# Second attention: which engine's queue issues the moves of Q's parts into the stack

**Profile.** How to read it: one execution, slowest core, us unless ns; L and a number is a source line. 1 busy time by engine, 2 the same in 40 slices (tenths; PEclk the granted TensorE clock), 3 DMA queues, 4 the chain that set the end, 5 groups by cost and what they waited for, 6 DMA issues and landing times.

```text
span 452.9 us, 7780 instructions
## 1 busy us (share of the span) xinstructions
PE 375.2 (83%) x2922; PEld 257.4 (57%) x2930; DVE 297.8 (66%) x601; ACT 220.7 (49%) x446; POOL 165.2 (36%) x254
## 2 busy tenths in 40 slices
PE   4840964999998799899989999998989898959853
PEld 3710712768666465667766766776657554636432
DVE  7220285896458756968887796878788655576550
ACT  2610000650384177487657747765845685604630
POOL 1760000230243145363626455462703444713630
PEclk9975565999999899999999999999999998996986
DMA  7699900009096596948668493938661092390010
GB/s 239 82 113 262 224 1 13 1 18 123 4 146 89 61 116 80 123 58 98 95 94 103 53 165 53 123 63 129 78 75 50 5 141 55 49 139 2 3 46 23
DMA packets 34360, 38.46 MB, mean 85 GB/s; under 512 B 6988, under 2 KB 29900, under 8 KB 34324
## 3 DMA queue, kind: packets, MB, share of 16 engines
q1 hardware_dynamic: 31268, 28.80, 45.8%
q0 software_dynamic: 3056, 9.18, 11.0%
HBM read 9.35 MB, written 2.10 MB: 25 GB/s over the span
## 4 chain that ended last, share of the span: by engine, by line
PE 58%; DVE 19%; DMA 8%; issue 5%; ACT 4%; SPq 4%; POOL 0%; ACTq 0%; DVEq 0%; POOLq 0%
PE side L987 13%; PE weighed L1194 9%; PE scoreT L1156 6%; PE side L1108 6%; PE score L1126 5%; PE side L976 5%; PE scoreT L976 4%; DMA w_bout<-bout_in 4%; DVE nmaxB L787 4%; SPq L252 3%; PE scoreT L1174 3%; PE score L1142 3%; DVE invA L839 3%; DVE nmaxA L787 2%; DMA QB<-partB 2%
## 5 line engine op out<-in xcount | busy, mean ns | idle before, releaser
L474 ACT ACTIVATE prob<-scoreT 128x512 f32<-128x512 f32 x224 | 131.0, 599 | 125.7 <-PE scoreT L1174 68.9
L787 DVE TENSOR_REDUCE nmaxA<-score 128x2 f32<-128x512 f32 x128 | 85.8, 685 | 65.7 <-PE score L1126 64.7
L787 DVE TENSOR_REDUCE nmaxB<-score 128x2 f32<-128x512 f32 (+1 forms) x96 | 65.2, 684 | 25.3 <-PE score L1142 24.3
L338 POOL TENSOR_SCALAR_AFFINE_SELECT prob<-prob 128x256 f32<-128x256 f32 (+1 forms) x96 | 45.9, 485 | 83.3 <-ACT prob L474 82.0
L1126 PE MATMUL score<-KA,QA 96*128 96x256 bf16 x256 | 51.6, 286 | 9.9 <-DVE nmaxA L787 6.4
L1156 PE MATMUL scoreT<-QA,KA 98*128 98x256 bf16 x256 | 49.3, 276 | 6.7 <-DMA QA<-shiftA 4.0
L987 PE MATMUL side<-oA,w2qk 128*128 128x256 f32 x128 | 35.3, 402 | 9.8 <-DVE oA L869 9.6
L1142 PE MATMUL score<-KB,QB 96*128 96x128 bf16 (+1 forms) x256 | 38.6, 254 | 3.0 <-DMA QB<-partB 1.9
L987 PE MATMUL side<-x,w_wqk 128*128 128x256 f32 x128 | 35.6, 413 | 6.5 <-DMA x<-xT_in 6.5
L1156 PEld LDWEIGHTS scoreT<-QA,KA 98*128 98x128 bf16 x256 | 21.9, 98 | 32.1 <-issue 14.9
L1174 PE MATMUL scoreT<-QB,KB 98*128 98x256 bf16 (+1 forms) x256 | 37.9, 253 | 2.1 <-ACT prob L474 1.7
(11 more groups left out here) (175 smaller groups left out, 608.5 us busy)
## 6 DMA issues: line engine op xcount, KB each, us to landing
KA<-partA SPq DMA_DIRECT2D x40, 128.0 KB, 7.0
QA<-partA SPq DMA_DIRECT2D x40, 128.0 KB, 7.0
KB<-partB SPq DMA_DIRECT2D x40, 128.0 KB, 5.4
QB<-partB SPq DMA_DIRECT2D x40, 128.0 KB, 5.8
x<-xT_in POOLq DMA_DIRECT2D x8, 256.0 KB, 15.4
xres<-xo_in POOLq DMA_DIRECT2D x6, 256.0 KB, 7.9
y_out_dram<-ybuf POOLq DMA_DIRECT2D x5, 256.0 KB, 6.0
QA<-partA POOLq DMA_DIRECT2D x8, 128.0 KB, 5.5
```

The costliest lines, as they stand in the source:

```text
L338: pool.affine_select(out=block, in_=block, compare_op=ALU.is_ge, fill=0.0, base=0, pattern=[[0, 2 if i < 4 else 4], [1, P]], channel_multi ...
L474: act.activation(prob[unit % 2][:, at:at + 2 * S], scoreT[k % 2][:], ACT.Exp, scale=SCALE).then_inc(t_exp[n], 1)
L787: dve.tensor_reduce(to, score[k % 2][:].rearrange("p (h s) -> p h s", s=cols), AX.X, ALU.max, negate=True).then_inc(s_max[n], 1)
```

**Starting point.**

- median of three: 454.4 us (452.9 to 454.89)
- profiled execution: its own time, its span: 454.71 us, 452.9 us
- busy share: PE, PE weight load, VectorE, ScalarE, GpSimd: 83%, 57%, 66%, 49%, 36%
- chain that ended last: PE, VectorE, DMA, issue, ScalarE, SyncE's issuing: 58%, 19%, 8%, 5%, 4%, 4%
- mean granted TensorE clock, share of full speed: 0.92
- DMA queues: hardware, software: 28.80 MB (45.8%), 9.18 MB (11.0%)

**Task.**

```python
def reference(x, cond_256, ...):
    x = x + _L0_attn_ref(_L0_cond_ref(x, cond_256, ...), in_proj_w, in_proj_b, out_proj_w, out_proj_b)
    return x + _L0_ffn_ref(_L0_cond2_ref(x, cond_256, ...), w_freq_real, w_freq_imag, bias)

def _L0_cond_ref(...):           # first attention ("A"): 16 heads of 16, gated by a small network
    attn = softmax(einsum('bhid,bhjd->bhij', q, k) / sqrt(HD))
    coh = sigmoid(tanh(comb @ Wc1.T + bc1) @ Wc2.T + bc2)
    mod = attn * coh[..., None]
    mod = mod / (mod.sum(-1, keepdims=True) + 1e-08)
    mod = (1.0 - fi) * mod + fi * fa[:, None, :, None]
    return einsum('bhij,bhjd->bhid', mod, v)... @ Wout.T + bout

def _L0_attn_ref(...):           # second attention ("B"): 16 heads of 16, causal
    scores = where(mask, -inf, einsum('bqhd,bkhd->bhqk', q, k) * d ** (-0.5))
    ctx = einsum('bhqk,bkhd->bqhd', softmax(scores), v)
    return ctx... @ out_proj_w.T + out_proj_b
```

**Change tried.** ScalarE now issues the three high moves of B's Q itself, right behind its cast of Q's high part (unit 11 of the second half of a step, and in the tail), and the two middle moves right behind its cast of Q's middle part (unit 2 of the first half of the next step, and in the tail). SyncE keeps B's K moves alone, and waits for K's cast only, which comes ahead of Q's. Attention A's moves and the low parts stay as they were.

```diff
                 for part in which:
-                    sp.wait_ge((high, mid)[part][n], 2 * (b + 1))
+                    sp.wait_ge((high, mid)[part][n], 2 * (b + 1) if n == "A" else 2 * b + 1)
                     if part == 0:
                         at_least(sp, t_mm[n], SCORES[n] * (b - 1))
-                    for _, slot, name in (move for move in STACK if move[0] == part):
+
+                    for _, slot, name in (move for move in STACK if move[0] == part and (n == "A" or move[2] == "K")):
                         sp.dma_start(att[name][slot_of][slot * HD:(slot + 1) * HD, :, :],
...
+            def stack_q(b, part):
+
+                act.wait_ge((high, mid)[part]["B"], 2 * (b + 1))
+                if part == 0:
+                    at_least(act, t_mm["B"], SCORE_B * (b - 1))
+                for _, slot, _ in (move for move in STACK if move[0] == part and move[2] == "Q"):
+                    act.dma_start(B["Q"][b % 2][slot * HD:(slot + 1) * HD, :, :],
+                                  B["part"][0][:, 0, part, :]).then_inc(stacked["B"][b % 2], 16)
+
...
                     if k == 2 and there(s - 1):
                         split_mid("B", s - 1, 1)
+                        stack_q(s - 1, 1)
...
                         if k == 11:
                             store_qk("B", s, 1)
                             split_high("B", s, 1)
+                            stack_q(s, 0)
...
             store_qk("B", LAST, 1)
             split_high("B", LAST, 1)
+            stack_q(LAST, 0)
             take_even("B", LAST - 2, 1)
             split_mid("B", LAST, 0)
             split_mid("B", LAST, 1)
+            stack_q(LAST, 1)
             store_v_b(LAST)
```

**Forecast.** The prediction took TensorE to set the pace in a full step. From 454.4 us it added 7.8 us for six passages, less about 0.4 made up, with the tail at zero, for 461.8 us (range 456.5 to 466.0).

**Outcome.** Run time went up by 3.9%.

The changed kernel takes 471.73 us (median of four, 470.89 to 472.68) against 454.21 us before (median of four, 452.9 to 454.89): a ratio of 1.039 with a 95% interval of 1.0358 to 1.0422, so it is slower by 17.5 us. The profiled execution has a span of 469.2 us where that of before had 452.9, and these 16.3 us are what the traces can explain.

A forecast was written before the change was run, and what follows sets the result against it.

The forecast's parts named there:

- The mechanism of the passages: Between steps, three ScalarE issues at about 601 ns each start the first exponential 1.3 to 1.4 us later, shifting TensorE's transpose.
- The term of the passages: Six passages, into steps 2 to 7, each shift B's transpose and TensorE's work behind it by 1.3 us: 7.8 us.
- What comes later in the step depends on TensorE, so little of it is made up: Behind B's transpose in each step, the delay mostly stays; about 0.4 us is made up in the steps.
- The middle issues: At unit 2, two issues of the middle moves delay an exponential by about 1.1 us, just about hidden by two score banks.
- The tail: Earlier moves save at most 1.93 us, five ScalarE issues delay VB by some 2 us: -1 to +1, zero in the middle.
- the case of cheap issues: ScalarE issues cost well under 0.2 us; steps keep their length, the tail gives back up to 1.9 us, for 452.7 us.
- The quicker moves: The change removes queueing on SyncE; in full steps nothing waits for B's stack, in the tail TensorE waits 1.93 us.

**Why the prediction was right in its direction and too small in its size.**

The prediction forecast 461.8 us, 7.4 us slower, with 456.5 to 466.0 as the range. The kernel took 471.73 us against 454.21, 17.5 us slower (ratio 1.039, 1.0358 to 1.0422). The direction and the way by which the loss comes about were right; the sum left out what the longer waits do to the rest of the steps.

The main cause of the outcome is ScalarE's issuing of the three moves of Q's high part into the stack at the passage between two steps: it stands ahead of the new step's first exponential and the gate's exponential, and TensorE's transpose of the score maxima of the second attention (B) waits for the latter. With these three moves put back on SyncE, the two moves of Q's middle part still on ScalarE and K's moves still early, the kernel took 455.5 us (ratio to before 1.0035, 1.0 to 1.0071); with them alone on ScalarE and the two middle moves back on SyncE, it took 469.36 us (1.0332, 1.0302 to 1.0363).

- **The mechanism of the passages held.** One issue was forecast at SyncE's 601 ns and took a median of 622 ns on ScalarE. The first exponential was forecast to come 1.3 to 1.4 us later; the transpose's wait grew from 0.33 to 1.77 us, by 1.44, in four of six passages.
- **The term of the passages was too small: 7.8 us forecast, 9.7 measured.** In the other two, into steps 2 and 7, the waits grew by 1.90 and 2.05 us. Into step 7 three issues took 2.49 us in place of 1.87; the forecast used one median, 601 ns, for all of them, although single issues on SyncE had taken up to 1895 ns.
- **The step that failed: "What comes later in the step depends on TensorE, so little of it is made up", which was counted as 0.4 us back.** Instead the rest of the steps lost more: 3.85 us behind the first five transposes and 2.57 us from the last to the end, 6.4 us together. About half of it stands where only the clock fell, a term that the sum left at nothing: the trace of before gave a granted clock of 1.00 behind all six passages, and the forecast did not ask whether it would stay there, although the change was about to put a longer idle stretch ahead of each. In the changed kernel the mean clock fell to 0.58 to 0.63 over the 4 us behind three of the six transposes. Two of these, into steps 2 and 4, account for 1.40 and 1.68 of the 3.85 us. The other 0.77 stands where ScalarE's two issues of Q's middle moves (the middle issues) took long. In the 2.57 us of the last stretch a fall and a late exponential come together. With the high issues alone on ScalarE a half step with such a fall took 22.79 us against 21.12, and one without 21.11 or 21.12, so one fall cost 1.7 us. With TensorE kept busy in the waits by matmuls whose results nobody reads, the clock stayed at 1.00 behind all six, and the 3.85 us shrank to 1.0. The Trainium skill, "TensorE: Matmul & The Clock Gate", Part 1, says of the clock that "the default state is throttled, and activity releases the throttle"; the traces go that way, with 1.00 behind all six waits in the kernel before and in the one with the filled waits, and 0.58 over 4 us behind a wait of 1.77 us, but three other waits of that length in the same kernel had 1.00 behind them.
- **The middle issues were not always hidden.** The forecast had them delay an exponential by about 1.1 us, which the score banks would just about hide. That held where the two took 1.21 us. Where they took 2.42 us, TensorE waited 0.60 us for an exponential and the half step grew by 0.77; in the last step, where no score matmuls of a next batch are woven in, TensorE waited 1.12 us. With the middle issues as ScalarE's only ones TensorE waited once 2.03 us for an exponential and that half step grew by 0.92. Yet that kernel was slower than before by only 0.35% (0 to 0.71%), so they are the small part.
- **The tail came out near zero as forecast, in part by luck.** Forecast were 1.9 us saved against a delay of VB (V of B) of some 2 us. The wait of 1.93 us for the stack vanished, but TensorE waited 3.39 us for VB in place of 0.31, 3.1 us more, and from the last projection to the end it was still 65.4 us against 65.1. The forecast had no term for the clock here either: it was at 0.53 over 7.3 us behind the wait for the stack before, and at 0.55 over 3.8 us behind the wait for VB after. (The 452.7 us that the forecast named for the case of cheap issues are 1.7 us below 454.4, not the 1.9 that it gives back.)
- **The quicker moves were worth nothing.** Q's landed after a median of 4.9 us in place of 5.8 and K's after 4.3 in place of 5.4, and in the full steps nothing had waited for them. The Trainium skill, "DMA: Bandwidth & Descriptors", section "Issuing engines are not separate DMA queues", says that starting DMAs on several engines only saves the sequencer's time for starting them. The trace shows what that saving was worth here: the three issues that SyncE was spared at a passage, about 1.8 us at its median of 601 ns, cost ScalarE 1.87 us, and TensorE was waiting for ScalarE. The moves also landed 0.9 and 1.1 us sooner, so here more changed than the issue time, but in the full steps it brought nothing.

That the place and not ScalarE's load did it shows best where the three issues stood one place later, behind the gate's exponential: the six waits were 2.8 us in sum again, as before (12.5 in the changed kernel), and the stretch over the full steps took 223.55 us against 233.94 in the changed kernel and 220.38 before. That kernel still took 465.33 us (ratio to before 1.0209, 1.0153 to 1.0266), since its last step and tail lost 6.5 us, with a wait of 2.13 us for an exponential and a clock of 0.60 for 8 us behind it.

What stays open: why the clock falls behind some of these waits and not behind others of the same length, and why two or three issues now and then take 0.6 to 1.5 us longer. How the loss in the last step divides between the late exponential and the clock is not separated. What the falls cost in the times as a whole is not settled either: the kernel with the filled waits took 468.96 us (ratio to before 1.0321, 1.0282 to 1.036), and this interval just overlaps the changed kernel's (1.0358 to 1.0422).

**What to carry to other kernels.**

Moving DMA issues to an engine that is half idle is priced by what stands behind them in that engine's program: here 0.6 us an issue, three in a row, just ahead of an instruction that TensorE waits for. Find the next instruction on that engine with a waiter that has no slack, and put the issues behind it, or leave them on the queue with nothing else to do. Here the first gave back 6.4 of the 17.5 us, and leaving the high moves on SyncE nearly all. And when a change makes TensorE wait longer, allow for the clock behind the wait, and not only for the wait itself: in the two kernels with the high issues ahead of the gate's exponential it fell behind 7 of 12 such waits, and a fall cost 1.4 to 1.7 us where nothing else was late.

**What the runs showed of the hardware.**

- Behind some waits of TensorE of 1.77 us the granted clock fell from 1.00 to a mean of 0.57 to 0.60 over the next 4 us, but not behind all: of the waits of 1.76 to 1.78 us, one of four had such a fall behind it in the changed kernel, and two of four with the high issues alone. Behind the waits of 0.33 us before the change there was none.
- With TensorE kept busy in these waits by twelve matmuls whose results are not used, the clock was 1.00 over the 4 us behind all six.
- An issue of the same 128 KB move cost 601 ns on SyncE and 622 ns on ScalarE (medians), but up to 1895 ns on SyncE and 1831 ns on ScalarE in the changed kernel's trace and the one before. Three in a row took ScalarE between 1.86 and 2.87 us at the passages into steps 2 to 7, and in the rows shown it starts nothing else meanwhile.
